# Selective scan of a fused layer: GpSimd makes the diagonals of B, ScalarE computes the decays in one run

## The chip, the cores and the metric

One Trainium2 chip. The kernel runs as one program on all 8 of its cores; each core takes 4 of the 32 sequences (256 tokens of 64 each, in two tiles of 128 tokens). The cores exchange nothing. The metric is the device time of the slowest core in microseconds. Before the change it is 301.88 us (median of 3 runs, 301.78 to 302.11).

## The reference

The layer is cross-attention with a context, then a selective scan, then self-attention with a mixture of experts. Each part adds to the residual x. Only the scan is changed:

```python
x = x + xattn(layernorm(x), ctx)
x = x + scan_layer(layernorm(x))           # this part
x = x + ffn(layernorm(x))                  # self-attention, experts

def scan_layer(x):                         # B, L, 256
    dt_low, B, C = split(x @ x_proj_w.T)   # 128, 16, 16 columns
    dt = softplus(dt_low @ dt_proj_w.T + dt_proj_b)
    A = -exp(A_log)                        # 256 x 16
    # for each of 16 states n and each of 256 channels d, along the sequence:
    #   h[d, n] = exp(dt[d] * A[d, n]) * h[d, n] + dt[d] * x[d] * B[n]
    #   y[d]    = sum over n of h[d, n] * C[n]
    return y + D * x
```

## The kernel before

The program is four blocks in a row: cross-attention, scan, self-attention, experts. In each block every engine has its own list of instructions, written out by hand, and waits on semaphores. Between two blocks all engines meet at a barrier, so a block begins when the last engine has ended the one before.

The scan works on batches. `Q` is 16: two token tiles (`first` is tile 0, `second` tile 1), for each the two halves of the channels (128 each), for each half 4 groups of 4 states. Batch q is tile q // 8, half q % 2, and states by (q % 8) // 2, so two batches after each other use the same 4 states. One batch is a 128 x 512 tile: 128 channels, 4 states, 128 tokens. It needs:

- ScalarE: `decay` = exp(dt * A), four activations with one per-partition scale each (L994), into a ring of 5 buffers.
- TensorE (`make_input`, L1080): `BX` = dt * x * B as a product of `UT` (dt * x with the tokens on the partitions) with the diagonals of B (`on_diagonal`: for each of the 4 states a 128 x 128 diagonal matrix that holds B[n] of each token). Into a ring of 3 PSUM banks.
- TensorE (`spread_c`, L1089): `CB`, C of the 4 states on all partitions, 2 PSUM banks.
- VectorE: the scan itself (L1037, `decay` and `BX` in, `state` out), and one batch later the product with `CB` (`read_out`, L1024, `cy` out).
- GpSimd: adds two halves of `cy` (L1063, `cs` out), for all but the last two batches, which VectorE adds (L1029).
- TensorE (`add_up`, L1096): `cs` times the identity, added up in PSUM to `Y`.

The diagonals of B are made by ScalarE before: 4 copies of the identity with a per-partition scale (`diagonals`, L981) for every second batch. They sit between the decays in ScalarE's list, since each pair of batches has its own.

Tile 1 is prepared within the scan block, between tile 0's batches: layer norm (moments, `deviation` on GpSimd, `normalise` on VectorE), a turn by TensorE (L201), a copy (`keep`, L206), the projection (`project`, L214 and L217), three copies (`low_rank`, L223 to L225), the split of B and C in three parts (`split`, L231 to L234), `expand` (L240), `magnitude` and `positive` (L247, L253), exponential and logarithm, `step_sizes` (L278, L280, giving dt and u = dt * x), a turn of u (L267) and its copy to `UT` (L272). Tile 0's preparation is done within cross-attention, up to u; its turn and its copy are the first work of the scan block. A is exp(A_log) at cross-attention's end on ScalarE (L522), and is negated by VectorE at the start of the scan (L1016).

Names that the text uses below: BX, CB, cy, cs, Y as above; M0 and M1 are PSUM banks for tile 1's preparation; RING is 3, the number of buffers of state, cy and cs.

## Time and profile before

| what | value |
|---|---|
| median of 3 runs | 301.88 us |
| the profiled execution | 301.73 us |
| its slowest core (core 2), first to last instruction | 299.7 us |
| spans of the 8 cores | 296.7 to 299.7 us |
| the scan block on core 2 | 117.8 to 157.1 us |
| TensorE, VectorE, ScalarE, GpSimd busy, share of the span | 87%, 61%, 63%, 48% |

The rows below are of core 2, the slowest. The span is the time between the first and the last instruction of the core, and the execution takes about 2 us more than that. PE is TensorE, PEld its weight loads, DVE VectorE, ACT ScalarE, POOL GpSimd, SP the engine that issues the loads. In a timeline row stand the start in us, the duration in us (of a group of instructions from the first start to the last end), engine, line, operation, the tiles written and read, and in brackets the idle time before it and who ended it. The buffer numbers are left out in profile rows: `ss_decay` is any of the five.

The shares of busy time are means over four blocks with different limits. What counts for this change is the scan block alone, so the rows are read from there.

### The profile page before, as it was taken

The numbers are of one execution on the slowest core, as the hardware profiler recorded it, in microseconds if no ns is written. First come the engines' busy times: TensorE is split into PE (matmuls) and PEld (weight loads), VectorE is DVE, ScalarE is ACT, GpSimd is POOL, SyncE is SP. The second block draws the span as 40 slices with busy tenths as digits, with TensorE's granted clock in tenths as the row PEclk, the third lists the DMA queues.
The fourth block names the chain that finished last, engine by engine and source line by source line (L and its number), as shares of the span: only waits on it lengthen the run. The fifth ranks groups of instructions, "written<-read, shape, count | busy, mean of one in ns | idle before, by whom it ended". The sixth has DMA issues, their size and how long they took to land. (4 is left out here: it accounts for less than half of the span.)

```text
span 299.7 us, 5536 instructions; the slowest of 8 cores (296.7 to 299.7 us)
## 1 busy us (share of the span) xinstructions
PE 261.1 (87%) x1902; PEld 234.3 (78%) x1902; DVE 182.2 (61%) x417; ACT 187.8 (63%) x595; POOL 145.0 (48%) x152
## 2 busy tenths in 40 slices
PE   5587988889879696888967999999998799999994
PEld 4476967879769585454547899999997689999993
DVE  3677876666697526688984444434443446776762
ACT  3467997787778475798912466555544476566631
POOL 3387595585674441134410376776556034344342
PEclk9869999999999799999999999999999999999999
DMA  5997962620272021100000203432334415563001
GB/s 143 318 328 259 153 173 72 191 76 0 70 209 73 0 71 37 36 2 0 0 0 3 70 2 79 120 81 93 105 107 137 129 54 163 167 190 116 2 1 35
DMA packets 9883, 28.96 MB, mean 97 GB/s; under 512 B 1184, under 2 KB 2592, under 8 KB 9632
## 3 DMA queue, kind: packets, MB, share of 16 engines
q1 hardware_dynamic: 9024, 26.16, 28.5%
q0 software_dynamic: 688, 2.39, 4.0%
q8 instruction: 15, 0.25, 0.3%
q14 instruction: 12, 0.10, 0.1%
q10 hardware_dynamic: 144, 0.07, 0.1%
HBM read 29.13 MB, written 0.26 MB: 98 GB/s over the span
## 5 line engine op out<-in xcount | busy, mean ns | idle before, releaser
L115 POOL TENSOR_TENSOR w_low<-w_raw,w_high 128x1024 fp32r<-128x1024 f32 (+1 forms) x23 | 51.4, 2234 | 14.7 <-ACT w_high L110 13.6
L110 ACT ACTIVATE w_high<-w_raw 128x1024 fp32r<-128x1024 f32 (+1 forms) x53 | 50.1, 947 | 5.4 <-DMA w_raw<-w_attn_dram 5.4
L1581 POOL TENSOR_TENSOR me_HH<-me_hw,me_HH 128x256 fp32r<-128x256 f32 x25 | 22.2, 888 | 38.1 <-ACT me_HH L1487 38.0
L115 DVE TENSOR_TENSOR w_low<-w_raw,w_high 128x768 fp32r<-128x768 f32 (+1 forms) x30 | 34.1, 1138 | 4.3 <-ACT w_high L110 4.2
L126 PE MATMUL sa_J<-sa_HT,w_high 128*128 128x256 f32 x128 | 24.7, 291 | 0.9 <-DVE sa_HT L1285 0.9
L1319 POOL TENSOR_TENSOR sa_PR<-sa_PR,sa_rinv 128x256 f32<-128x256 f32 x16 | 9.8, 613 | 30.2 <-DVE sa_rinv L1262 30.2
L1037 DVE TENSOR_TENSOR_SCAN ss_state<-ss_decay,ss_BX 128x512 f32<-128x512 f32 x16 | 19.4, 1215 | 5.0 <-ACT ss_decay L994 4.5
L126 PE MATMUL me_ACC<-w_high,me_HH 128*128 128x256 f32 x100 | 22.2, 285 | 0.2
L1487 ACT ACTIVATE me_HH<-me_hw 128x256 fp32r<-128x256 f32 x25 | 10.5, 418 | 18.1 <-DVE me_hw L1552 17.7
L126 PE MATMUL xa_J<-w_high,xa_XT 128*128 128x256 f32 (+1 forms) x60 | 19.6, 379 | 1.5 <-DVE xa_XT L544 0.9
L1063 POOL TENSOR_TENSOR ss_cs<-ss_cy 128x256 f32<-128x256 f32 x14 | 10.2, 725 | 21.9 <-DVE ss_cy L1024 21.8
L126 PEld LDWEIGHTS sa_J<-sa_HT,w_high 128*128 128x128 f32 x128 | 19.5, 189 | 1.1 <-DVE sa_HT L1285 1.1
L1209 ACT ACTIVATE sa_PR<-sa_S,sa_nmax 128x128 f32<-128x128 f32 x32 | 11.5, 363 | 14.1 <-DVE sa_nmax L1257 14.1
L994 ACT ACTIVATE ss_decay<-si_dt,A 128x126 f32<-128x126 f32 x64 | 19.3, 385 | 0.0
L126 PE MATMUL me_G<-me_HT,w_high 128*128 128x256 f32 x100 | 18.8, 281 | 0.4 <-ACT me_sg L1481 0.4
L126 PE MATMUL me_U<-me_HT,w_high 128*128 128x256 f32 x100 | 18.7, 279 | 0.0
L837 PE MATMUL xa_T<-ident,xa_PR 128*128 128x128 f32 x64 | 9.7, 279 | 9.7 <-POOL xa_PR L719 9.7
L1552 DVE TENSOR_TENSOR me_hw<-me_C,me_hu 128x256 f32<-128x256 f32 x22 | 9.3, 425 | 14.4 <-PE me_C L1610 14.3
L126 PE MATMUL sa_J<-sa_HT,w_low 128*128 128x256 f32 x64 | 17.9, 280 | 0.0
L126 PEld LDWEIGHTS me_ACC<-w_high,me_HH 128*128 128x128 f32 x100 | 16.9, 188 | 1.0 <-POOL me_HH L1581 0.5
L704 POOL TENSOR_TENSOR xa_t<-xa_t 128x512 f32<-128x512 f32 x8 | 16.2, 2019 | 3.1 <-DVE xa_t L555 3.0
L699 POOL TENSOR_TENSOR xa_qn<-xa_t,xa_rs 128x512 f32<-128x512 f32 (+1 forms) x16 | 15.2, 948 | 4.9 <-ACT xa_rs L429 3.3
(256 smaller groups left out, 852.4 us busy)
## 6 DMA issues: line engine op xcount, KB each, us to landing
w_raw<-w_attn_dram SPq DMA_DIRECT2D x28, 512.0 KB, 6.0
w_raw<-w_moe_dram SPq DMA_DIRECT2D x25, 384.0 KB, 3.8
sel_e<-sel_e_dram POOLq DMA_DIRECT2D x1, 1408.0 KB, 7.8
sel_bc<-sel_bc_dram POOLq DMA_DIRECT2D x1, 768.0 KB, 10.3
xa_ctx_raw<-ctxT_dram SPq DMA_DIRECT2D x2, 256.0 KB, 9.1
plain<-plain_dram SPq DMA_DIRECT2D x1, 324.0 KB, 17.1
X<-x_dram SPq DMA_DIRECT2D x2, 128.0 KB, 6.4
xa_tab<-rope_norm_dram SPq DMA_DIRECT2D x1, 256.0 KB, 7.8
```

The source lines that it names most:

```text
L110: act.activation(self.part(HI, j), self.raw(j), ACT.Copy).then_inc(self.rounded, 1)
L115: engine.tensor_tensor(self.part(LO, j), self.raw(j), self.part(HI, j), ALU.subtract).then_inc(self.ready(j)[0], 1)
L126: last = pe.matmul(out, lhs(a), rhs(b), start=start and (a, b) == THREE[0], stop=stop and (a, b) == THREE[-1], **kw)
L699: return pool.tensor_tensor(qn[s % 2][:, heads, :], t1[s % 2][:, heads, :], rs[s % 2][:, heads, None].broadcast_to([P, heads.stop - heads. ...
L704: pool.tensor_tensor(t1[s % 2][:, 0:4, :], t1[s % 2][:, 0:4, :], t2[s % 2][:, 0:4, :], ALU.add).then_inc(t_sum, 1)
L994: last = act.activation(decay[q % DECAY_RING][:, m, :, 1:], inputs[t].dt[:, half, :].rearrange("p (b l) -> p b l", l=LEN)[:, :, 1:], ACT.E ...
L1037: dve.tensor_tensor_scan(state[q % RING][:].rearrange("p m t -> p (m t)"), decay[q % DECAY_RING][:].rearrange("p m b l -> p (m b l)"), BX[ ...
L1063: pool.tensor_tensor(cs[q % RING][:], cy[q % RING][:, 0:2, :], cy[q % RING][:, 2:4, :], ALU.add).then_inc(cs_full, 1)
L1209: last = act.activation(PR[h % 2][:, t, :], S[h % 2][:, t * P:(t + 1) * P], ACT.Exp, bias=nmax[h % 2][:, t:t + 1], accum_out=rsum[h % 2][: ...
L1319: pool.tensor_tensor(PR[h % 2][:], PR[h % 2][:], rinv[h % 2][:, :, None].broadcast_to([P, NT, P]), ALU.mult).then_inc(pr_full, 1)
L1487: act.activation(HH[i % 2][:, HI], hw[i % 2][:], ACT.Copy).then_inc(hh_hi, 1)
L1581: pool.tensor_tensor(HH[i % 2][:, LO], hw[i % 2][:], HH[i % 2][:, HI], ALU.subtract).then_inc(hh_full, 1)
```

## The change

Where the diagonals are made: GpSimd makes them, one tensor_tensor of 128 x 512 for each pair of batches (the identity, repeated over 4 states, times B, spread along the row), instead of 4 activations. The first one is made at the end of cross-attention's block into a tile of its own, `first_diagonal`. The second and the third come at the start of the scan on GpSimd, around tile 1's `deviation`, and the others behind the adds of batches 0, 2, 4, 6 and 8. So the diagonal of batches 6 and 7 stands behind the add of batch 0.

What moves to cross-attention: the exponential of A to ScalarE, a step earlier; its negation to GpSimd, at the block's end; tile 0's turn of u (TensorE) and its copy to UT (ScalarE), at the block's end.

What moves within the scan: ScalarE computes the decays of batches 0, 1 and 2 at once, and the steps of tile 1's preparation stand one or two batches later (`keep` behind batch 2 instead of 0, `low_rank` behind 3 instead of 2, `magnitude`, `exponential` and `logarithm` behind 5 instead of 4, `keep_u` behind 7 instead of 6). On VectorE tile 1's `normalise` stands behind the first scan instead of ahead of it. TensorE makes the first two inputs ahead of the first two `spread_c`, and `expand` stands one batch later.

```diff
+    def diagonals(self, pool, out, states, full):
+        pool.tensor_tensor(out, self.tables["ident"][:][:, None, :].broadcast_to([P, len(states), P]),
+                           self.BT[:, states[0]:states[0] + len(states), None].broadcast_to([P, len(states), P]), ALU.mult).then_inc(full, 1)
...
 cross-attention, ScalarE
+                if s == TILE0_LAST + 1:
+                    act.wait_ge(tables["plain_in"], 16 * PLAIN_TABLES)
+                    act.activation(tables["A"][:], tables["alog"][:], ACT.Exp).then_inc(tables["a_exp"], 1)
...
             first.logarithm(act)
-            act.activation(tables["A"][:], tables["alog"][:], ACT.Exp).then_inc(tables["a_exp"], 1)
+            first.keep_u(act, scan_banks[0])
...
 cross-attention, GpSimd, at the end
+            pool.wait_ge(tables["ident_in"], 16)
+            pool.wait_ge(first.bc_first, 1)
+            pool.wait_ge(tables["a_exp"], 1)
+            pool.tensor_scalar(tables["A"][:], tables["A"][:], -1.0, None, ALU.mult).then_inc(tables["a_exp"], 1)
+            first.diagonals(pool, tables["first_diagonal"][:], list(range(WIDE)), tables["b_diagonal"])
...
 cross-attention, TensorE, at the end
+            pe.wait_ge(first.rz_full, 1)
+            first.turn_u(pe, scan_banks[0])
...
 scan
+    DIAGONALS_BEHIND = {0: 6, 2: 8, 4: 10, 6: 12, 8: 14}
...
 scan, ScalarE
-            diagonals(0)
-            first.keep_u(act, M[0], UT[0])
-            act.wait_ge(consts, 1)
+            act.wait_ge(tables["a_exp"], 2)
...
-                if q % KD == 0 and q + KD < Q and (q + KD) % PER_TILE:
-                    diagonals(q + KD)
-                if q == 0:
+                if q == 2:
                     second.keep(act, M[0])
-                if q == 2:
+                if q == 3:
                     second.low_rank(act, M[1])
-                if q == 4:
+                if q == 5:
                     second.magnitude(act, M[0])
                     second.exponential(act)
                     second.logarithm(act)
-                if q == 6:
-                    diagonals(PER_TILE)
-                    second.keep_u(act, M[1], UT[1])
+                if q == 7:
+                    second.keep_u(act, M[1])
...
 scan, VectorE
-            dve.wait_ge(tables["a_exp"], 1)
-            dve.tensor_scalar(A[:], A[:], -1.0, None, ALU.mult).then_inc(consts, 1)
...
-            second.normalise(dve)
...
                 if q:
                     read_out(q - 1)
+                else:
+                    second.normalise(dve)
...
 scan, GpSimd
             second.constants(pool)
+            diagonals(KD)
             second.deviation(pool)
+            diagonals(2 * KD)
...
                 pool.tensor_tensor(cs[q % RING][:], cy[q % RING][:, 0:2, :], cy[q % RING][:, 2:4, :], ALU.add).then_inc(cs_full, 1)
+                if q in DIAGONALS_BEHIND:
+                    diagonals(DIAGONALS_BEHIND[q])
...
 scan, TensorE
-            first.turn_u(pe, M[0])
-            for q in range(2):
-                spread_c(q)
             pe.wait_ge(first.xf_full, 2)
             for q in range(2):
                 make_input(q)
-            second.turn(pe, M[0])
+            for q in range(2):
+                spread_c(q)
...
+                if q == 0:
+                    second.turn(pe, M[0])
                 if q == 1:
                     second.project(pe, M[1])
-                if q == 2:
+                if q == 3:
                     second.expand(pe, M[0])
                     skip(1)
```

ScalarE's list at the start of the scan block, before. `si0` is tile 0's preparation, `si1` tile 1's, and `ss` the scan's own tiles:

```order
L981 ACTIVATE ss_on_diagonal0<-ident,si0_BT 128x128 [waits si0_bc_first]
L981 ACTIVATE ss_on_diagonal0<-ident,si0_BT 128x128 x3
L272 ACTIVATE ss_UT0<-ss_M0 128x256 [waits si0_filled]
L994 ACTIVATE ss_decay0<-si0_dt,A 128x2x63 [waits si0_dt_full,ss_consts]
L994 ACTIVATE ss_decay0<-si0_dt,A 128x2x63 x3
L981 ACTIVATE ss_on_diagonal0<-ident,si0_BT 128x128 [waits si0_bc_first]
L981 ACTIVATE ss_on_diagonal0<-ident,si0_BT 128x128 x3
L206 ACTIVATE si1_XF<-ss_M0 128x256 [waits si1_filled]
L994 ACTIVATE ss_decay1<-si0_dt,A 128x2x63 x4
L994 ACTIVATE ss_decay2<-si0_dt,A 128x2x63 x4
```

The same place in the changed kernel, from the last instruction of cross-attention on:

```order
L272 ACTIVATE si0_UT<-xa_J0 128x256 [waits si0_filled]
L311 UNCONDITIONAL_BRANCH
L995 UNCONDITIONAL_BRANCH [waits barrier_Pool_Activation_PE_DVE_SP_release]
L1005 ACTIVATE ss_decay0<-si0_dt,A 128x2x63 [waits si0_dt_full,a_exp]
L1005 ACTIVATE ss_decay0<-si0_dt,A 128x2x63 x3
L1005 ACTIVATE ss_decay1<-si0_dt,A 128x2x63 x4
L1005 ACTIVATE ss_decay2<-si0_dt,A 128x2x63 x4
L206 ACTIVATE si1_XF<-ss_M0 128x256 [waits si1_filled]
L1005 ACTIVATE ss_decay3<-si0_dt,A 128x2x63 x4
L223 ACTIVATE si1_BT<-ss_M1 128x16 [waits si1_filled]
L224 ACTIVATE si1_DL<-ss_M1 128x128
```

Three decay batches now stand in a row at the front, and no diagonals lie between them; the copy to UT0 is in the block before.

TensorE's list before, at the start of the scan block (`si0_u` is dt * x of tile 0):

```order
L267 MATMUL ss_M0<-ident,si0_u 128x128 [waits si0_u_full,diag_full,converted_in]
L267 MATMUL ss_M0<-ident,si0_u 128x128
L1089 MATMUL ss_CB0<-si0_BC,sel_bc 128x128 [waits si0_bc_full]
L1089 MATMUL ss_CB0<-si0_BC,sel_bc 128x128 x3
L1089 MATMUL ss_CB1<-si0_BC,sel_bc 128x128 x4
L1080 MATMUL ss_BX0<-ss_on_diagonal0,ss_UT0 128x512 [waits ss_b_diagonal,si0_xf_full]
L1080 MATMUL ss_BX1<-ss_on_diagonal0,ss_UT0 128x512 [waits ss_b_diagonal]
L201 MATMUL ss_M0<-ident,si1_xn 128x128 [waits si1_xn_full]
L201 MATMUL ss_M0<-ident,si1_xn 128x128
L1072 MATMUL ss_Y<-diag,si0_XF 128x128 [waits si0_xf_full]
L1072 MATMUL ss_Y<-diag,si0_XF 128x128
```

The same place in the changed kernel; the two turns of u are the last work of cross-attention's block:

```order
L267 MATMUL xa_J0<-ident,si0_u 128x128 [waits si0_u_full,si0_rz_full]
L267 MATMUL xa_J0<-ident,si0_u 128x128
L311 UNCONDITIONAL_BRANCH
L1081 UNCONDITIONAL_BRANCH [waits barrier_Pool_Activation_PE_DVE_SP_release]
L1096 MATMUL ss_BX0<-first_diagonal,si0_UT 128x512 [waits si0_xf_full,b_diagonal,diag_full,converted_in]
L1096 MATMUL ss_BX1<-first_diagonal,si0_UT 128x512 [waits b_diagonal]
L1105 MATMUL ss_CB0<-si0_BC,sel_bc 128x128 [waits si0_bc_full]
L1105 MATMUL ss_CB0<-si0_BC,sel_bc 128x128 x3
L1105 MATMUL ss_CB1<-si0_BC,sel_bc 128x128 x4
L1088 MATMUL ss_Y<-diag,si0_XF 128x128 [waits si0_xf_full]
L1088 MATMUL ss_Y<-diag,si0_XF 128x128
L1096 MATMUL ss_BX2<-ss_on_diagonal1,si0_UT 128x512 [waits b_diagonal]
```

The first product BX0 is the scan block's first instruction, with nothing of this block ahead of it. Tile 1's turn moved behind BX2.

GpSimd's list before, from the start of the scan block:

```order
L183 MEMSET si1_eps 128x1
L184 MEMSET si1_mhalf 128x1
L190 TENSOR_TENSOR si1_rstd<-si1_mv,si1_eps 128x1 [waits si1_mv_full,si1_var_full]
L192 TENSOR_TENSOR si1_rstd<-si1_rstd,si1_mhalf 128x1 [waits si1_var_full]
L1063 TENSOR_TENSOR ss_cs0<-ss_cy0 128x256 [waits ss_cy_full]
L1063 TENSOR_TENSOR ss_cs1<-ss_cy1 128x256 [waits ss_cy_full]
L1063 TENSOR_TENSOR ss_cs2<-ss_cy2 128x256 [waits ss_cy_full]
```

GpSimd's list in the changed kernel, from the end of cross-attention:

```order
L748 TENSOR_SCALAR A<-A 128x32 [waits a_exp,si0_bc_first,ident_in]
L276 TENSOR_TENSOR first_diagonal<-ident,si0_BT 128x512
L311 UNCONDITIONAL_BRANCH
L1059 UNCONDITIONAL_BRANCH [waits barrier_Pool_Activation_PE_DVE_SP_gather]
L183 MEMSET si1_eps 128x1
L184 MEMSET si1_mhalf 128x1
L276 TENSOR_TENSOR ss_on_diagonal1<-ident,si0_BT 128x512 [waits si0_bc_first]
L190 TENSOR_TENSOR si1_rstd<-si1_mv,si1_eps 128x1 [waits si1_mv_full,si1_var_full]
L192 TENSOR_TENSOR si1_rstd<-si1_rstd,si1_mhalf 128x1 [waits si1_var_full]
L276 TENSOR_TENSOR ss_on_diagonal2<-ident,si0_BT 128x512 [waits si0_bc_first]
L1077 TENSOR_TENSOR ss_cs0<-ss_cy0 128x256 [waits ss_cy_full]
L276 TENSOR_TENSOR ss_on_diagonal3<-ident,si0_BT 128x512 [waits si0_bc_first]
```

The diagonals stand in front of the adds, and the first of the block in front of `deviation`; `ss_on_diagonal4`, which waits for tile 1's B, stands ahead of the add of batch 3.

## Rows read from the trace of the kernel before

**Rows 1.** Waits, 117 to 157 us: waiter, releaser, total us, times, longest

```profile
DVE ss_state L1037 <- ACT ss_decay L994: 4.5, 3, 2.1
```

**Rows 2.** Timeline of VectorE: start us, duration us, engine, line, operation, tiles

```profile
117.07 0.42 DVE L595 TENSOR_TENSOR X<-xa_ACC,X 128x256 f32<-128x256 f32 x1
...
119.68 0.41 DVE L196 TENSOR_SCALAR si_xn<-X,si_mv,si_rstd 128x256 f32<-128x256 f32 x1 [1.00 <-POOL si_rstd L192]
120.61 1.22 DVE L1037 TENSOR_TENSOR_SCAN ss_state<-ss_decay,ss_BX 128x512 f32<-128x512 f32 x1 [0.51 <-PE ss_BX L1080]
...
128.76 1.22 DVE L1037 TENSOR_TENSOR_SCAN ss_state<-ss_decay,ss_BX 128x512 f32<-128x512 f32 x1 [2.07 <-ACT ss_decay L994]
...
130.60 0.28 DVE L231 TENSOR_TENSOR si_BC<-ss_M,si_BC 32x128 bf16<-32x128 f32 x1
...
131.55 1.22 DVE L1037 TENSOR_TENSOR_SCAN ss_state<-ss_decay,ss_BX 128x512 f32<-128x512 f32 x1
...
133.26 0.60 DVE L253 TENSOR_SCALAR si_rz<-ss_M,plain 128x128 f32<-128x128 f32 x2
133.78 1.21 DVE L1037 TENSOR_TENSOR_SCAN ss_state<-ss_decay,ss_BX 128x512 f32<-128x512 f32 x1
...
135.49 1.21 DVE L1037 TENSOR_TENSOR_SCAN ss_state<-ss_decay,ss_BX 128x512 f32<-128x512 f32 x1
...
152.25 1.21 DVE L1037 TENSOR_TENSOR_SCAN ss_state<-ss_decay,ss_BX 128x512 f32<-128x512 f32 x1
```

**Rows 3.** Timeline of ScalarE, end of cross-attention and scan

```profile
115.19 0.22 ACT L522 ACTIVATE A<-plain 128x32 f32<-128x32 f32 x1
117.78 1.28 ACT L981 ACTIVATE ss_on_diagonal<-ident,si_BT 128x128 f32<-128x128 f32 x4 [2.37 <-PEq L306]
...
127.08 0.18 ACT L223 ACTIVATE si_BT<-ss_M 128x16 f32<-128x16 f32 x1 [1.60 <-PE ss_M L217]
...
127.48 2.42 ACT L994 ACTIVATE ss_decay<-si_dt,A 128x126 f32<-128x126 f32 x8
...
130.97 0.59 ACT L247 ACTIVATE si_az<-ss_M,plain 128x128 f32<-128x128 f32 x2
...
132.36 2.42 ACT L994 ACTIVATE ss_decay<-si_dt,A 128x126 f32<-128x126 f32 x8
...
140.55 2.42 ACT L994 ACTIVATE ss_decay<-si_dt,A 128x126 f32<-128x126 f32 x8
...
144.05 2.42 ACT L994 ACTIVATE ss_decay<-si_dt,A 128x126 f32<-128x126 f32 x8
```

**Rows 4.** Timeline of TensorE in the scan's first batches

```profile
117.95 0.41 PE L267 MATMUL ss_M<-ident,si_u 128*128 128x128 f32 x2 [1.16 <-PEq L306]
...
119.38 1.98 PE L1080 MATMUL ss_BX<-ss_on_diagonal,ss_UT 128*128 128x512 f32 x4 [0.57 <-ACT ss_UT L272]
...
125.28 1.22 PE L214 MATMUL ss_M<-si_XF,plain 128*128 128x128 f32 x8
...
126.89 1.10 PE L1080 MATMUL ss_BX<-ss_on_diagonal,ss_UT 128*128 128x512 f32 x2
...
128.06 0.66 PE L1096 MATMUL ss_Y<-ident,ss_cs 128*128 128x128 f32 x4
128.56 0.61 PE L240 MATMUL ss_M<-si_DL,plain 128*128 128x128 f32 x4
```

**Rows 5.** GpSimd's groups by shape, whole span: count, busy us, mean ns, idle before

```profile
L1063 POOL TENSOR_TENSOR ss_cs<-ss_cy 128x256 f32<-128x256 f32 x14 | 10.2, 725 | 21.9 <-DVE ss_cy L1024 21.8
...
L699 POOL TENSOR_TENSOR xa_qn<-xa_t,xa_rs 128x512 f32<-128x512 f32 x8 | 8.6, 1070 | 3.8 <-ACT xa_rs L429 3.3
```

**Rows 6.** Line L704 alone: durations in ns, least, median, most

```profile
L704 POOL TENSOR_TENSOR xa_t<-xa_t x8: 1294/2140/2312, 14.9 to 88.8; 128x512 f32<-128x512 f32 x8
```

**Rows 7.** Timeline of GpSimd, last step of cross-attention

```profile
110.14 0.82 POOL L719 TENSOR_TENSOR xa_PR<-xa_PR,xa_rinv 128x384 f32<-128x384 f32 x1
```

**Rows 8.** 102 to 106 us: engines busy, granted clock, DMA share, GB/s

```profile
102.00:106.00 4.00, 4.00 (x16) 3.37 (x15) 0.78 (x2) 0.67 (x2) 0.00 (x0) 0.60 0.00 0
```

More of the change, by code:

```diff
@@ L166, in __init__ @@
         self.bc_left = k.sb("bc_left", [2 * DSTATE, P])
-        self.BT = k.sb("BT", [P, DSTATE])
+        self.BT, self.UT = k.sb("BT", [P, DSTATE]), k.sb("UT", [P, KD, P])
         self.az, self.rz, self.ez, self.lz, self.dt, self.u = (k.sb(n, [P, KD, P]) for n in ("az", "rz", "ez", "lz", "dt", "u"))
@@ L903, in _ @@
                 run(s)
+            pe.wait_ge(first.rz_full, 1)
+            first.turn_u(pe, scan_banks[0])
+WIDE = 4
 def load_tables(sp, tables, d):
@@ L949, in selective_scan @@
         state, cy = ([sb(f"{n}{j}", [P, WIDE, P]) for j in range(RING)] for n in ("state", "cy"))
-        UT, on_diagonal = [sb(f"UT{t}", [P, KD, P]) for t in range(NT)], [sb(f"on_diagonal{t}", [P, DSTATE, P]) for t in range(NT)]
+        on_diagonal = {j: sb(f"on_diagonal{j}", [P, WIDE, P]) for j in range(1, Q // KD)}
+        on_diagonal[0] = tables["first_diagonal"]
         cs = [sb(f"cs{j}", [P, 2, P]) for j in range(RING)]
@@ L956, in selective_scan @@
         Y = k.ps("Y", [P, NT, KD, P])
[L958 to L959 removed]
+        b_diagonal = tables["b_diagonal"]
+        cb_full, decay_full, bx_full, state_full, cy_full, cs_full, y_full, cs_dve = (
+            sem(n) for n in ("cb_full", "decay_full", "bx_full", "state_full", "cy_full", "cs_full", "y_full", "cs_dve"))
         def batch(q):
@@ L976, in _ @@
         def _(act):
-            def diagonals(q):
-                t, _, states = batch(q)
-                act.wait_ge(inputs[t].bc_first, 1)
-                for n in states:
-                    last = act.activation(on_diagonal[t][:, n, :], ident[:], ACT.Copy, scale=inputs[t].BT[:, n:n + 1])
-                last.then_inc(b_diagonal, 1)
-            diagonals(0)
-            first.keep_u(act, M[0], UT[0])
-            act.wait_ge(consts, 1)
+            act.wait_ge(tables["a_exp"], 2)
             for q in range(Q):
@@ L1053, in _, with diagonals @@
         def _(pool):
+            def diagonals(q):
+                t, _, states = batch(q)
+                pool.wait_ge(inputs[t].bc_first, 1)
+                inputs[t].diagonals(pool, on_diagonal[q // KD][:], states, b_diagonal)
             second.constants(pool)
+            diagonals(KD)
             second.deviation(pool)
+            diagonals(2 * KD)
             for q in range(ON_POOL):
@@ L1074, in make_input @@
             def make_input(q):
-                t, half, states = batch(q)
+                t, half, _ = batch(q)
                 pe.wait_ge(b_diagonal, q // KD + 1)
@@ L1079, in make_input @@
                     pe.wait_ge(state_full, q - BB_RING + 1)
-                pe.matmul(BX[q % BB_RING][:, :], UT[t][:, half, :], on_diagonal[t][:, states[0]:states[0] + WIDE, :], start=True, stop=True).then_inc(bx_full, 1)
+                pe.matmul(BX[q % BB_RING][:, :], inputs[t].UT[:, half, :], on_diagonal[q // KD][:], start=True, stop=True).then_inc(bx_full, 1)
             def spread_c(q):
@@ L1723, in perceiver_layer @@
             "plain": sb("plain", [P, sum(PLAIN_WIDTHS.values())]),
-            "A": sb("A", [P, KD, DSTATE]), "diag": sb("diag", [P, KD, P]),
+            "A": sb("A", [P, KD, DSTATE]), "diag": sb("diag", [P, KD, P]), "first_diagonal": sb("first_diagonal", [P, WIDE, P]),
+            "b_diagonal": whole.enter_context(nc.semaphore("b_diagonal")),
             "a_exp": whole.enter_context(nc.semaphore("a_exp")), "diag_full": whole.enter_context(nc.semaphore("diag_full")),
```

7 lines of the change are left out of this document (2 added, 5 removed).

## Prediction

> **What bounds the kernel now.** Start with the waits of the scan block (117 to 157 us), not with the page's shares of busy time, which mix four blocks. VectorE waited for ScalarE's decays three times, 4.5 us in all, once for 2.1 us [rows 1]. Then read VectorE's timeline [rows 2]: it runs scan (1.14 us to the next start) and product, and where nothing holds it one batch takes 1.71 us (133.78 to 135.49). The first scan starts at 120.61, the sixteenth at 152.25. The first step has no product in it (1.14), fourteen at 1.71 follow: 25.1 us, and 31.6 passed. Of the 6.5 between, tile 1's work on VectorE takes 0.95 (the split, 130.60 to 131.55) and 0.52 (`positive`, 133.26 to 133.78), the three waits are 4.5, and 0.5 is a slower pace.
>
> Then ScalarE's timeline [rows 3]. Four activations of a decay batch take about 1.2 us (2.42 for eight), four of the diagonals 1.28 (some 1.16 to the next start). Per pair of batches that is 2.42 plus 1.26 less overlap: the pairs at 140.55 and 144.05 lie 3.50 apart, 1.75 per batch. So ScalarE, not VectorE, sets the pace even in the smooth part, by 0.04 per batch, and where tile 1's preparation comes on top it falls behind. All eight diagonals are on ScalarE's path: some 9.3 us of its list.
>
> GpSimd has room: it waited 21.8 us for products in the adds [rows 5]. TensorE does product and CB in 1.17 and the two sums in 0.50 (126.89, 128.06, 128.56 in [rows 4]), 1.67 per batch: close to VectorE's 1.71, but below it.
>
> **The change part by part.** I follow the new lists in time, with durations from before.
>
> *Start of the block.* Cross-attention's block ends today with the residual at 117.49 (117.07 and 0.42); ScalarE starts the next at 117.78, TensorE at 117.95 [rows 2 to 4]. Now the block must also hold the turn of u and its copy. u is done at about 117.1 (the residual starts behind it); the turn takes 0.41, the copy I take from the nearest 128x256 operation, 0.41. That ends at some 117.95, so the block starts later by 0.5: ScalarE 118.25, TensorE 118.4. The end of the copy costs nothing else. Before, 1.43 us passed on TensorE ahead of BX0 (117.95 to 119.38); now BX0 is first. From BX0's start to the first scan it was 1.23. So the first scan starts at 119.63 instead of 120.61: 0.98 gained. Decay 0 is there at 118.25 plus 1.26, 119.5, just ahead.
>
> *What moved into cross-attention.* The exponential of A (0.22, [rows 3]) is now ahead of step 7's softmax exponentials. GpSimd's next work for TensorE there starts at 110.14, only when its own 2.4 us of weight work is over [rows 7], about 1.2 us after the reciprocal it needs; that hides the 0.22. Without that cover it would cost 0.1 to 0.2. The negation of A and the first diagonal follow on GpSimd at 111, 6 us ahead of need. Nothing is queued behind them but the barrier. Cost 0.
>
> *Price of a GpSimd diagonal.* The trace has none. The same form (128x512, multiplied by a column spread along the row) takes 1.07 [rows 5]; the add of two full 128x512 tiles took between 1.29 and 2.31 [rows 6]. I take 1.07, the nearest in form; 0.7 (the 128x256 add) is the lower bound, 2.31 the upper. At 1.07, two adds (0.73 each) and one diagonal are 2.5 per pair of batches against 3.42 on VectorE. Even at 1.9 it would keep up; at 2.31 a pair takes 3.77, and four such pairs could hold up the sums by 0.35 each, 1.4 us at most.
>
> *Start of GpSimd's list.* Memsets, a diagonal, then `deviation`: 118.4, 119.5, some 120.3. Now `normalise` stands behind the first scan (119.63 plus 1.14, 120.77), so GpSimd is not late; it takes 0.35 of VectorE between scans 0 and 1 that was ahead of scan 0 before. Scan 1 at 121.1, scan 2 at 122.8, scan 3 at 124.5. Decays 1 and 2 end at 120.7 and 121.9. `keep` then waits for the turn, which stands behind BX2: about 122.5. Decay 3 from 122.8 to 124.0. No wait for ScalarE up to here; before, there were two (3.4 us).
>
> *Tile 1's preparation.* TensorE, after CB2 (which waits for the product of batch 0, at 122.9), starts `project` at 123.4 and is done at 125.2 (125.28 to 127.08 before, [rows 3, 4]). `low_rank` runs to 125.7, decay 4 to 126.9, decay 5 to 128.0. VectorE: product 2 until 126.3, split to 127.25, scan 4 at 127.25: no wait. Now the new weak place: `expand` stands one batch later. From 125.0 TensorE does two batches' worth (1.67 each) before it, so starts it at 128.3, done 128.9; `magnitude` (0.59) ends at 129.5. VectorE has finished product 3 at 129.0 and stands at `positive` until 129.5: a new wait of 0.6. Scan 5 at 130.1. Queued behind it is only VectorE's own line.
>
> *Second half.* ScalarE's chain of three functions takes 1.39 (130.97 to 132.36), so decay 6 is there at 131.6, 0.2 ahead of scan 6 (131.8); decay 7 at 132.7 against 133.5. GpSimd makes dt and u from 130.4 to 132.0; TensorE turns u at 132.7, the copy is done at 133.4, BX8 at 134.6, decay 8 at 134.6; scan 8 wants them at 135.25. Slack 0.65. From there VectorE alone sets the pace: 1.71 each, scan 15 at 147.2 instead of 152.25.
>
> *Sum.* 152.25 less 147.2 is 5.0. Split by place: 1.0 at the start, 4.5 of waits for decays gone, 0.5 from the pace, against 0.35 for `normalise` and 0.6 at `positive`. Behind scan 15 the lists are as before, and the next blocks too. The profiled execution took 301.73 with a span of 299.7: it becomes 294.7 and 296.7. The median is 0.15 above that execution: 296.9.
>
> **A rule against the change.** VectorE scans and multiplies with one operand in PSUM, and the adds on GpSimd beside them have a mean of 725 ns [rows 5], while the 128x512 add in cross-attention, beside VectorE's weight work on two SBUF tiles, ran up to 2312 against 1294 [rows 6]. The Trainium skill, "SBUF — State Buffer", section "SBUF: two separate sides", states that VectorE with two SBUF inputs or in a two-port mode and GpSimd hold a shared port pair by turns, the later one blocked for the whole instruction. By that rule the diagonals beside scans stay free, as rows 5 show for the adds; if the scan counted as a two-input operation after all, we would have the last rival below.
>
> **Rivals.**
>
> *A: the new waits are larger.* The late `expand` and tile 1's u have little cover: 0.2 for decay 6, 0.65 for BX8. Should TensorE lose another batch there (1.67), by waiting for a product just missed, scan 5 and all behind it come 1.5 later: 298.4. For it: TensorE's 1.67 against 1.71 leaves it nothing to catch up with. Against: in the first batches it is ahead. Smaller forms of this give 297.5.
>
> *B: TensorE's clock.* Between 102 and 106 us the granted clock was 0.60 [rows 8] after TensorE had stood still, part of the time at 1.2 instead of 2.4 GHz. That cost about 1.6 us (0.4 of 4 us). If the earlier end of the scan lets one more such stretch fall into self-attention or the experts on the slowest core, 1.6 to 2 comes back: 298.7. Against: in the scan the clock held although TensorE waited more than it will.
>
> *C: ScalarE was not the bound.* If GpSimd's adds behind the diagonals, at 2.31, hold up the sums, the 5.0 shrinks by 1.4 to 2: 298.6. The idle 21.8 speaks against it.
>
> *D: slower.* If each of the seven diagonals of the scan holds VectorE off SBUF for its length, from 1.07 to 2.31, the block loses 7.5 to 16 us against 5.0 gained. Break-even is at 0.72 us per diagonal (5.0 / 7); at 1.07 it is 304.4, and that is the time I give it. The constant 725 ns of the adds beside the scans speaks against it.
>
> **How the numbers follow.** Forecast 0.74, A 0.11, B 0.07, C 0.03, D 0.03, no change of any sort (a cover that I missed) 0.02. The predicted time is the forecast's, 296.9. Its own range is 296.1 to 297.9: the copy at the block's end, the `positive` wait of 0 to 1.2, the step of 1.70 to 1.75. The range for 8 in 10 is 295.9 to 298.8, which takes in A, B and C for the most part. This kernel's measurement can tell 0.2% (0.6 us) from no change. Faster by more than that: 0.94. Within: 0.02. Slower: 0.04.
>
> **What would show it.** In the changed kernel's trace: the first scan about 1.0 us sooner, the waits of the scan for decays down from 4.5 to under 0.5; batches 8 to 15 at 1.71 to 1.72 a step, 12.0 from scan 8 to 15 instead of 12.2; a diagonal of about 1.05 us on GpSimd; `positive` idle for about 0.6; the sixteenth scan about 5.0 us sooner. The forecast is wrong if the scan then waits for BX (rival A), if a diagonal takes over 1.9, if scans lengthen from 1.22 beside diagonals (D), or if the block ends 5 us sooner and the total does not follow (B).

## The result and the profile after

The changed kernel takes 297.78 us (median of 5 runs) against 302.11 us for the kernel before; the medians lie 4.3 us apart. The ratio is 0.9843, with a 95% interval of 0.9817 to 0.9869: 4.7 us less (4.0 to 5.5). Timed a second time beside two variants the ratio was 0.9836 (0.9815 to 0.9858). The prediction was 296.9 us, 5.0 us less; the median lies 0.9 above it and inside the range of 295.9 to 298.8. Runs in which a die had a lower clock (323.18 us in the first series, 315.36 us and one of 326.19 us of the kernel before in the second) are in the medians and left out of the ratios.

The spans of the cores, with the slowest and the fastest core:

```profile
core 1: 292.8 us, clock 0.988
...
core 5: 295.6 us, clock 0.977
...
die 0 (median of its cores): 294.0 us, clock 0.983
die 1 (median of its cores): 294.6 us, clock 0.980
```

The slowest core is now core 5. What moved is in the scan block, and there all eight cores agree to 0.1 us, with one exception in the table. I use four marks on VectorE: the end of cross-attention's residual, the first scan, the sixteenth, and the last addition.

| us, on every core | before | changed | predicted |
|---|---|---|---|
| residual's end to first scan | 3.12 | 2.41 (2.50 on two cores) | 2.14 |
| first scan to sixteenth | 31.65 | 27.49 | 27.57 |
| sixteenth scan to last addition | 4.12 (4.63 on one core) | 4.12 | as before |

The timeline of VectorE in the changed kernel, core 5, which answers to [rows 2]:

```profile
117.61 0.42 DVE L603 TENSOR_TENSOR X<-xa_ACC,X 128x256 f32<-128x256 f32 x1
...
120.53 1.22 DVE L1042 TENSOR_TENSOR_SCAN ss_state<-ss_decay,ss_BX 128x512 f32<-128x512 f32 x1 [0.75 <-PE ss_BX L1096]
121.67 0.39 DVE L196 TENSOR_SCALAR si_xn<-X,si_mv,si_rstd 128x256 f32<-128x256 f32 x1
121.97 1.22 DVE L1042 TENSOR_TENSOR_SCAN ss_state<-ss_decay,ss_BX 128x512 f32<-128x512 f32 x1
...
128.16 1.22 DVE L1042 TENSOR_TENSOR_SCAN ss_state<-ss_decay,ss_BX 128x512 f32<-128x512 f32 x1
...
130.41 0.61 DVE L253 TENSOR_SCALAR si_rz<-ss_M,plain 128x128 f32<-128x128 f32 x2 [0.44 <-ACT si_az L247]
130.93 1.21 DVE L1042 TENSOR_TENSOR_SCAN ss_state<-ss_decay,ss_BX 128x512 f32<-128x512 f32 x1
...
136.06 1.21 DVE L1042 TENSOR_TENSOR_SCAN ss_state<-ss_decay,ss_BX 128x512 f32<-128x512 f32 x1
...
148.02 1.21 DVE L1042 TENSOR_TENSOR_SCAN ss_state<-ss_decay,ss_BX 128x512 f32<-128x512 f32 x1
```

The residual ends at 118.03, the first scan starts 2.50 later. Tile 1's `normalise` sits between the first two scans and takes 0.30 of the line (121.67 to 121.97). `positive` has waited 0.44 for `magnitude`. From the ninth scan (136.06) to the sixteenth (148.02) a batch takes 1.71. There is no wait for a decay any more where [rows 1] had 4.5 us.

ScalarE, which answers to [rows 3]:

```profile
118.29 0.38 ACT L272 ACTIVATE si_UT<-xa_J 128x256 f32<-128x256 f32 x1 [2.45 <-PE xa_J L267]
119.02 3.60 ACT L1005 ACTIVATE ss_decay<-si_dt,A 128x126 f32<-128x126 f32 x12 [0.35 <-PEq L311]
123.34 0.39 ACT L206 ACTIVATE si_XF<-ss_M 128x256 f32<-128x256 f32 x1 [0.72 <-PE ss_M L201]
...
126.03 0.18 ACT L223 ACTIVATE si_BT<-ss_M 128x16 f32<-128x16 f32 x1 [1.15 <-PE ss_M L217]
...
129.75 0.63 ACT L247 ACTIVATE si_az<-ss_M,plain 128x128 f32<-128x128 f32 x2 [0.90 <-PE ss_M L240]
...
131.18 2.42 ACT L1005 ACTIVATE ss_decay<-si_dt,A 128x126 f32<-128x126 f32 x8
```

Twelve activations in a row are the decays 0 to 2. ScalarE then waits itself: 0.72 for tile 1's turn, 1.15 for the projection, 0.90 for `expand`. The first two waits are harmless, for the decays that VectorE needs next are done; the third comes back as VectorE's wait of 0.44 at `positive`.

TensorE, which answers to [rows 4], and GpSimd:

```profile
117.84 0.41 PE L267 MATMUL xa_J<-ident,si_u 128*128 128x128 f32 x2 [0.51 <-DVE si_u L285]
119.32 1.96 PE L1096 MATMUL ss_BX<-first_diagonal,si_UT 128*128 128x512 f32 x4 [1.07 <-PEq L311]
...
129.10 0.61 PE L240 MATMUL ss_M<-si_DL,plain 128*128 128x128 f32 x4
```

```profile
119.03 1.04 POOL L276 TENSOR_TENSOR ss_on_diagonal<-ident,si_BT 128x512 f32<-128x512 f32 x1
120.03 0.19 POOL L190 TENSOR_TENSOR si_rstd<-si_mv,si_eps 128x1 f32<-128x1 f32 x1
...
120.84 1.03 POOL L276 TENSOR_TENSOR ss_on_diagonal<-ident,si_BT 128x512 f32<-128x512 f32 x1
```

The turn of u ends at 118.25, the copy at 118.67 (118.29 and 0.38), but BX0 starts only at 119.32. `expand` stands at 129.10. A diagonal on GpSimd takes 1.04.

### The profile page after: what moved, and what is told of

Its sections match the earlier page's. It is cut to its first block and busy times, and to the rows that moved or that the text cites. A ratio compares the mean times of both kernels' runs of the same rounds, so it can differ in the third digit from the quotient of the medians.

```text
span 295.6 us, 5514 instructions; the slowest of 8 cores (292.8 to 295.6 us)
## 1 busy us (share of the span) xinstructions
PE 260.4 (88%) x1902; PEld 235.8 (80%) x1902; DVE 180.9 (61%) x416; ACT 178.7 (60%) x563; POOL 152.3 (52%) x161
## 5 line engine op out<-in xcount | busy, mean ns | idle before, releaser
L115 DVE TENSOR_TENSOR w_low<-w_raw,w_high 128x768 fp32r<-128x768 f32 (+1 forms) x30 | 33.5, 1118 | 6.6 <-ACT w_high L110 6.5
L1042 DVE TENSOR_TENSOR_SCAN ss_state<-ss_decay,ss_BX 128x512 f32<-128x512 f32 x16 | 19.4, 1210 | 0.8 <-PE ss_BX L1096 0.8
L1273 DVE TENSOR_REDUCE sa_nmax<-sa_S 128x2 f32<-128x256 f32 x16 | 6.8, 425 | 17.6 <-PE sa_S L1367 17.6
L850 PEld LDWEIGHTS xa_T<-ident,xa_PR 128*128 128x128 f32 x64 | 7.0, 140 | 12.4 <-POOL xa_PR L727 12.4
```

The costliest lines, as they stand in the source:

```text
L115: engine.tensor_tensor(self.part(LO, j), self.raw(j), self.part(HI, j), ALU.subtract).then_inc(self.ready(j)[0], 1)
L850: mm = pe.transpose(T[bank][:, part * 256 + pair * P:part * 256 + (pair + 1) * P], PR[b][:, pair, col:col + P], ident[:])
L1042: dve.tensor_tensor_scan(state[q % RING][:].rearrange("p m t -> p (m t)"), decay[q % DECAY_RING][:].rearrange("p m b l -> p (m b l)"), BX[ ...
```

## The experiments

Eleven variants were run, and the changed kernel once more. Those with one profiled run are judged by the marks above, which repeat within 0.2 us from core to core, or fall into two groups where that is said.

**1. The diagonals alone.** The kernel before, with all diagonals on GpSimd and nothing else moved.

```diff
 scan, ScalarE
-            diagonals(0)
             first.keep_u(act, M[0], UT[0])
...
-                if q % KD == 0 and q + KD < Q and (q + KD) % PER_TILE:
-                    diagonals(q + KD)
 scan, GpSimd
             second.constants(pool)
+            diagonals(0)
             second.deviation(pool)
+            diagonals(KD)
+            diagonals(2 * KD)
...
+                if q in (0, 2, 4, 6, 8):
+                    diagonals(q + 6)
```

> The kernel before, with one part of the change alone: GpSimd makes all eight diagonals (the first at the start of the scan block, the others at the places of the change), and nothing else is moved. Measures: from the end of the residual to the first scan (before 3.12 us, changed 2.41), and from the first scan to the sixteenth (before 31.64, changed 27.49). My theory (ScalarE's list was the bound, the diagonals were its surplus): ScalarE loses 9.3 us of work, so first to sixteenth falls to 28.5 to 29.5, with a wait of some 1.3 us left ahead of scan 1, since decay 1 still stands behind tile 1's copy; the first scan 2.9 after the residual; total about 298.5 to 299.5. Rival 1 (the reordering on ScalarE is what gains, the diagonals matter little): first to sixteenth stays at 30.5 or more, total 300.5 or more. Rival 2 (the diagonals are all of it): 27.5, total 297.5.

Measured: ratio 1.0022 (0.9998 to 1.0046), median 302.75 us. No gain at all. First to sixteenth scan 31.03, the first scan 4.03 behind the residual: from the residual on 35.06 us, where the kernel before has 34.77. The theory missed, and what the first rival said of both numbers came (30.5 or more, 300.5 or more). ScalarE in this kernel, core 2:

```profile
118.76 1.27 ACT L986 ACTIVATE ss_decay<-si_dt,A 128x126 f32<-128x126 f32 x4 [0.18 <-DVE A L1005]
121.93 0.38 ACT L206 ACTIVATE si_XF<-ss_M 128x256 f32<-128x256 f32 x1 [1.90 <-PE ss_M L201]
122.21 2.42 ACT L986 ACTIVATE ss_decay<-si_dt,A 128x126 f32<-128x126 f32 x8
127.39 0.18 ACT L223 ACTIVATE si_BT<-ss_M 128x16 f32<-128x16 f32 x1 [2.77 <-PE ss_M L217]
```

ScalarE stands still for 1.90 us behind decay 0 and for 2.77 behind decay 2: it has nothing to do, yet VectorE waits for decays. The reason is the order. Behind decay 0 stands the copy that waits for TensorE's turn, behind decay 2 the three copies that wait for the projection, and the next decays stand behind them. TensorE's side of it:

```profile
121.45 0.44 PE L201 MATMUL ss_M<-ident,si_xn 128*128 128x128 f32 x2 [0.66 <-DVE si_xn L196]
...
125.36 0.40 PE L1090 MATMUL ss_CB<-si_BC,sel_bc 96*128 96x128 bf16 x4 [1.30 <-DVE ss_cy L1013]
125.59 1.22 PE L214 MATMUL ss_M<-si_XF,plain 128*128 128x128 f32 x8
```

The projection (L214) stands behind a CB that waits 1.30 us for VectorE's product, and that product comes only behind the scan that had waited for a late decay. So the three engines wait for each other in a ring.

VectorE and GpSimd in the same kernel:

```profile
117.74 0.98 DVE L1005 TENSOR_SCALAR A<-A 128x32 f32<-128x32 f32 x1
...
120.28 1.12 DVE L196 TENSOR_SCALAR si_xn<-X,si_mv,si_rstd 128x256 f32<-128x256 f32 x1 [1.00 <-POOL si_rstd L192]
121.32 1.21 DVE L1026 TENSOR_TENSOR_SCAN ss_state<-ss_decay,ss_BX 128x512 f32<-128x512 f32 x1
123.50 1.22 DVE L1026 TENSOR_TENSOR_SCAN ss_state<-ss_decay,ss_BX 128x512 f32<-128x512 f32 x1 [0.98 <-ACT ss_decay L986]
...
129.07 1.22 DVE L1026 TENSOR_TENSOR_SCAN ss_state<-ss_decay,ss_BX 128x512 f32<-128x512 f32 x1 [2.06 <-ACT ss_decay L986]
```

```profile
117.65 1.04 POOL L1047 TENSOR_TENSOR ss_on_diagonal<-ident,si_BT 128x512 f32<-128x512 f32 x1
...
120.21 2.08 POOL L1047 TENSOR_TENSOR ss_on_diagonal<-ident,si_BT 128x512 f32<-128x512 f32 x2
```

The waits for decays ahead of the second and fourth scan are still there (0.98 and 2.06). And two operations have grown. The negation of A takes 0.98 (0.18 before): it starts at 117.74, while GpSimd's diagonal runs from 117.65 to 118.69. `normalise` takes 1.12 (0.41 before, [rows 2]): GpSimd began two diagonals at 120.21, the first ending near 121.25. These two holds put the first scan back by 0.9 us. They also put tile 1's turn back, by at most the 0.66 that TensorE waited for `si_xn`, so the run may understate by that much what the load is worth at the start. The later waits are as long as in the kernel before, though.

**2. The order alone.** The changed kernel, with diagonals 2 to 8 back on ScalarE.

```diff
 scan, ScalarE
+                if q % KD == 0 and q + KD < Q and (q + KD) % PER_TILE:
+                    diagonals(q + KD)
+                if q == 6:
+                    diagonals(PER_TILE)
 scan, GpSimd
-            diagonals(KD)
             second.deviation(pool)
-            diagonals(2 * KD)
...
-                if q in DIAGONALS_BEHIND:
-                    diagonals(DIAGONALS_BEHIND[q])
```

> The changed kernel, with diagonals 2 to 8 back on ScalarE behind decays 0, 2, 4, 6, 8, 10 and 12 (and 6), where they were; the first stays with cross-attention's GpSimd, and all moves of tile 1's steps stay. My theory: ScalarE's list from decay 0 on is 16 x 1.165 + 7 x 1.165 + 2.35 of tile 1's steps, 29.1 us, plus some waits: first scan to sixteenth 29 to 30.5 (changed 27.49), pace in the second half back to 1.75 per batch, total 1.5 to 3 us above the changed kernel. Rival 1 (reordering gains): first to sixteenth 28 or less, total within 0.6 of the changed kernel. Rival 2 (only the diagonals): 31.6, total 4 above it.

Measured: ratio 0.9936 (0.9916 to 0.9955), first to sixteenth 29.7 to 29.9, first scan at 2.4 to 2.5. The theory's range holds. VectorE waits for decays again, here on core 3 between 116 and 155 us (waiter, releaser, total, times, longest):

```profile
DVE ss_state L1053 <- ACT ss_decay L1012: 1.5, 4, 0.7
```

With the new order the load of the diagonals is worth 2.3 us (29.8 to 27.5); with the old order it was worth 0.6 (31.6 to 31.0).

**3. The old order within the changed kernel.** GpSimd's diagonals and all moves across the blocks stay; tile 1's steps go back to their old places.

```diff
-                if q == 2:
+                if q == 0:
                     second.keep(act, M[0])
-                if q == 3:
+                if q == 2:
                     second.low_rank(act, M[1])
-                if q == 5:
+                if q == 4:
                     second.magnitude(act, M[0])
...
-                if q == 7:
+                if q == 6:
                     second.keep_u(act, M[1])
...
 scan, TensorE
-                if q == 3:
+                if q == 2:
                     second.expand(pe, M[0])
```

> The changed kernel, with tile 1's steps on ScalarE back behind decays 0, 2, 4 and 6 (instead of 2, 3, 5 and 7) and expand behind batch 2. GpSimd still makes the diagonals, so ScalarE has 28% less to do than before. Theory after the runs so far (what held the scan was the order, since each of tile 1's steps waits for a step of TensorE that itself waits for a VectorE product, and the next decays stand behind it; load alone was the smaller part): decay 1 comes some 2.9 us late and decay 3 some 2 us, first scan to sixteenth 31 to 33, at or above the 31.64 of the kernel before. Rival (my prediction's reading, ScalarE's load was the bound): 27 to 28.5.

Measured: first to sixteenth 33.2 on six cores and 34.4 on two, above the kernel before and a little above the theory's 31 to 33; the one run took 305.84 us beside 303.88. Its waits between 116 and 155 us (waiter, releaser, total, times, longest), core 3:

```profile
DVE ss_state L1042 <- ACT ss_decay L1005: 6.0, 3, 2.9
...
ACT si_UT L272 <- PE ss_M L267: 3.2, 1, 3.2
ACT si_XF L206 <- PE ss_M L201: 3.0, 1, 3.0
...
ACT si_BT L223 <- PE ss_M L217: 2.8, 1, 2.8
```

VectorE waits 6.0 us for decays while ScalarE waits 3.0, 2.8 and 3.2 us for TensorE. The waits ahead of the fourth scan (2.07) and the eighth (1.07) are the same on these six cores as in the kernel before and in experiment 1, to 0.02 us. So this part of the 4.5 us, 3.1, comes from the order, with the diagonals on ScalarE or without them. Only the wait ahead of the second scan differs: 1.36 before, 0.98 in experiment 1, 2.87 here. TensorE's turn now stands behind BX2 and so comes later than before; with tile 1's copy left behind decay 0 that is worse than the kernel before.

**4. The start of the block.** Three parts, one run each. First, tile 0's turn of u and its copy back in the scan block:

```diff
 cross-attention
-            first.keep_u(act, scan_banks[0])
-            pe.wait_ge(first.rz_full, 1)
-            first.turn_u(pe, scan_banks[0])
 scan
+            first.keep_u(act, M[0])
+            first.turn_u(pe, M[0])
```

> The changed kernel, with tile 0's turn of u and its copy back at the start of the scan block. My theory: the block starts 0.7 us sooner again (0.29 behind the residual instead of 0.99), but BX0 then waits for turn and copy: the first scan 2.6 to 2.8 us behind the residual (changed 2.41, before 3.12), so the move to cross-attention itself is worth 0.2 to 0.4, and the rest of the start's gain is that ScalarE has no diagonal ahead of the copy and TensorE no CB ahead of BX0. Rival (the move is all of the start's gain): 3.1. First to sixteenth unchanged, 27.5.

Measured: 2.57, and 27.49. Moving the turn and the copy across the barrier is worth 0.16 us, a little less than expected. The other 0.55 of the start's gain is left for what no longer stands ahead of the copy and of BX0; that is a difference, and no run takes those moves apart.

Second, the first diagonal in the scan block:

```diff
-            first.diagonals(pool, tables["first_diagonal"][:], list(range(WIDE)), tables["b_diagonal"])
...
             second.constants(pool)
+            diagonals(0)
             diagonals(KD)
```

> The changed kernel, with the first diagonal made at the start of the scan block by GpSimd, ahead of the second, instead of in cross-attention. My theory: BX0 waits for it, some 0.7 to 0.8 us (GpSimd starts 0.9 behind the residual, needs 0.1 of memsets and 1.04), and tile 1's deviation moves 1.0 us back, so VectorE waits for rstd at normalise: first scan 3.1 to 3.3 behind the residual, first to sixteenth 27.5 to 28.2. Rival (nobody waits for the first diagonal): 2.41 and 27.49 as in the changed kernel.

Measured: the first scan at 3.39 to 3.46, 0.98 later than in the changed kernel and a little above the 3.1 to 3.3 of the theory; first to sixteenth 27.49 on three cores, as there, but 29.1 on five. Those five have TensorE's granted clock down. Core 2, busy us by engine (PE, PEld, DVE, ACT, POOL), granted clock, DMA, GB/s:

```profile
118.00:121.00 3.00, 0.72 (x5) 0.31 (x3) 1.68 (x11) 1.39 (x5) 1.08 (x3) 1.00 0.04 12
122.00:124.00 2.00, 2.00 (x8) 0.82 (x7) 1.60 (x3) 1.59 (x6) 1.77 (x4) 0.61 0.20 80
```

TensorE had waited 1.97 us for the diagonal, behind some waiting at the end of cross-attention (the wait is 2.0 on all eight cores); its clock then went from 2.4 to 1.2 GHz for part of the stretch (0.61 in 122 to 124 us). The third scan waited 1.02 for BX2, and the block lost another 1.65. So on most cores the early first diagonal is worth up to 2.6 us, of which I had seen 0.7 to 0.8.

Third, the negation of A back on VectorE, beside GpSimd's second diagonal:

```diff
 cross-attention, GpSimd
-            pool.tensor_scalar(tables["A"][:], tables["A"][:], -1.0, None, ALU.mult).then_inc(tables["a_exp"], 1)
 scan, VectorE
+            dve.tensor_scalar(A[:], A[:], -1.0, None, ALU.mult).then_inc(tables["a_exp"], 1)
             second.moments(dve)
```

> The changed kernel, with the negation of A (tensor_scalar, 128x32, SBUF to SBUF) back on VectorE at the start of the scan, where GpSimd now makes a diagonal at the same time. Theory (a VectorE operation from SBUF to SBUF with one tensor waits until GpSimd's running instruction ends, as it took 0.98 instead of 0.18 us in the kernel with only the diagonals moved): the negation takes 0.9 to 1.0, the first decay starts 1.0 later than in the changed kernel, the first scan 3.3 to 3.5 behind the residual (changed 2.41). Rival (the 0.98 had another cause, and the place of the negation is free): it takes 0.18, first scan 2.4 to 2.6.

Measured: it takes 0.98, and the first scan is at 3.42. VectorE and GpSimd, core 7:

```profile
118.63 0.98 DVE L1022 TENSOR_SCALAR A<-A 128x32 f32<-128x32 f32 x1
```

```profile
118.53 1.04 POOL L276 TENSOR_TENSOR ss_on_diagonal<-ident,si_BT 128x512 f32<-128x512 f32 x1
```

And the same with GpSimd's `deviation` ahead of both diagonals:

```diff
 scan, GpSimd
-            diagonals(KD)
             second.deviation(pool)
+            diagonals(KD)
             diagonals(2 * KD)
```

> As the run before, but GpSimd does tile 1's deviation first and both diagonals behind it, so no GpSimd instruction runs beside the negation. Theory (GpSimd's instruction held it): the negation is back at 0.18, first scan 2.5 to 2.7 behind the residual; tile 1's normalise may now be held by a diagonal, up to 1.0 us, first to sixteenth 27.5 to 28.5. Rival: the negation stays at 0.9 or more, or normalise is at 0.4 whatever GpSimd does.

Measured: first scan at 2.61, first to sixteenth 28.12. Core 4:

```profile
117.68 0.18 DVE L1022 TENSOR_SCALAR A<-A 128x32 f32<-128x32 f32 x1
...
120.34 1.20 DVE L196 TENSOR_SCALAR si_xn<-X,si_mv,si_rstd 128x256 f32<-128x256 f32 x1
```

```profile
119.36 2.03 POOL L276 TENSOR_TENSOR ss_on_diagonal<-ident,si_BT 128x512 f32<-128x512 f32 x2
```

The negation is back at 0.18 with no GpSimd instruction beside it, and `normalise`, which now meets the diagonals, takes 1.20. So this operation, a tensor_scalar from SBUF to SBUF, waits for GpSimd's running instruction. Not every operation of VectorE in SBUF does. In the changed kernel on core 2 the moments of tile 1 run beside a diagonal and take the 0.42 and 0.18 us that they take without one:

```profile
117.18 0.43 DVE L177 BATCH_NORM_STATS2 si_stats<-X 128x6 f32<-128x256 f32 x1
...
117.65 0.18 DVE L180 BATCH_NORM_AGGREGATE si_mv<-si_stats 128x2 f32<-128x6 f32 x1
```

```profile
117.09 1.04 POOL L276 TENSOR_TENSOR ss_on_diagonal<-ident,si_BT 128x512 f32<-128x512 f32 x1
```

The changed kernel escapes the hold at both places: the negation is GpSimd's own, and `normalise` meets only the last 0.2 us of a diagonal (121.67 against 121.87; on most cores 0.3, which puts the second scan back by 0.06).

**5. GpSimd's load.** Five diagonals more than are used, each into a tile of its own.

```diff
                     diagonals(DIAGONALS_BEHIND[q])
+                    pool.tensor_tensor(spare[q][:], ident[:][:, None, :].broadcast_to([P, WIDE, P]),
+                                       first.BT[:, 0:WIDE, None].broadcast_to([P, WIDE, P]), ALU.mult)
```

> The changed kernel, in which GpSimd makes five diagonals more than are used (one copy into a spare tile behind each of the diagonals of batches 6 to 14), 1.04 us each, 5.2 us of work. My theory (GpSimd is covered and the scan and the product of VectorE, with one operand in PSUM, are not held up by it): scans stay at 1.21 to 1.22 us; per pair GpSimd has 2 x 0.73 + 2 x 1.04 = 3.54 against 3.42 on VectorE, so the sums slip a little: first to sixteenth 27.5 to 28.5. Rival (each GpSimd instruction holds VectorE off SBUF): scans or products lengthen, first to sixteenth 31 or more.

Measured: 27.49 on every core, to 0.01 us as in the changed kernel. The scans' mean is 1210 ns, the products' 665, the extra diagonals' 1038. The slip that the theory expected did not come. Neither the load on GpSimd nor a hold on VectorE's scans costs anything here.

**6. The wait that the change brought in.** `expand` back behind batch 2, `magnitude` left behind decay 5.

```diff
-                if q == 3:
+                if q == 2:
                     second.expand(pe, M[0])
```

> The changed kernel, with TensorE's expand (and the skip of tile 1) back behind batch 2 instead of 3; ScalarE's magnitude stays behind decay 5. My theory: magnitude waited 0.90 us for expand and VectorE's positive 0.44 for magnitude, so expand is the last of that chain; with it 1.6 us sooner, both waits go: first scan to sixteenth 26.9 to 27.1 instead of 27.49. Rival (the place of expand is hidden, BX5 or CB4 come late instead, since expand and skip now stand ahead of them): 27.5 or more.

Measured: 27.0 on every core. The wait at `positive` was the 0.44 seen, and it goes with its cause.

**7. TensorE's clock behind the scan.** The changed kernel's core 5, around the end of the scan:

```profile
148.00:152.00 4.00, 2.84 (x20) 2.27 (x20) 3.26 (x6) 0.00 (x0) 0.72 (x1) 1.00 0.00 0
152.00:156.00 4.00, 2.97 (x14) 2.90 (x14) 2.86 (x10) 0.89 (x4) 0.13 (x2) 0.59 0.01 4
```

The clock was full until 152 us and down to a mean of 0.59 in the next four. Four of eight cores show such a stretch at 150 to 157 us, against one before. The variant adds matmuls of no use in the gaps; `keep_warm` issues n products of the identity with itself, 128x128:

```diff
-            for q in (Q - 2, Q - 1):
+            for q, n in ((Q - 2, 2), (Q - 1, 1)):
+                keep_warm(pe, M[0], ident, n)
                 add_up(q)
+            keep_warm(pe, M[0], ident, 3)
```

The changed kernel beside it:

> The changed kernel itself, timed beside the two that follow. 297.0 to 298.0. In its profile above four of eight cores had TensorE's clock down to 0.50 for some 3 us around 150 to 156 us, against one core of eight before the change; if that is its habit, two to six cores show it again.

It took 297.59 us; four cores had the stretch again.

> The changed kernel, with six matmuls of no use (128x128) on TensorE in the gaps of the scan's tail: two ahead of the sums of batch 14, one ahead of those of batch 15, three behind them. Theory (the clock falls there because TensorE stands still in the tail, which now comes at another moment; it costs a core 0.4 to 0.9 us in self-attention's first steps): no core shows a clock under 0.99 between 146 and 158 us, and the ratio to the kernel before is 0.001 to 0.003 below that of the changed kernel. Rival 1 (the fall is not from the tail's gaps): it stays on some cores. Rival 2 (the slowest core is set by cross-attention's stretch at 100 us): the fall goes, the time does not move.

Measured: no core has a granted clock under 0.99 between 144 and 166 us. But the ratio is 0.9834 (0.9815 to 0.9854) against 0.9836: the fall goes and no gain in time is shown, as the second rival said. From the last addition to the first product of self-attention with its turned input (`sa_HT`) pass 5.76 us on every core with the clock held and 6.23 to 6.39 on every core with the stretch, in both profiles of the changed kernel. So the stretch costs a core 0.5 to 0.6 us there. Whether this reaches the slowest core cannot be told from these runs; the cores differ by over 2 us already at the end of cross-attention, where most have another such stretch near 100 us.

**8. Both.** The warm tail and the early `expand` together, the two diffs above.

> The changed kernel with both: the warm tail and expand behind batch 2. First scan to sixteenth 27.0 as measured with expand alone (27.49 in the changed kernel), and the clock held in the tail. Time 0.5 to 1.2 us below the changed kernel, 296.5 to 297; ratio to the kernel before 0.981 to 0.984. If the gains hide behind the slowest core's clock in cross-attention, it is within 0.3 us of the changed kernel.

Measured: 296.14 us, ratio 0.9807 (0.9785 to 0.9829), first to sixteenth 27.0, the clock held in the tail. It has the lowest ratio of those measured, 0.003 (0.9 us) below the changed kernel beside it, and comes out a little below what was expected. But the intervals of the two overlap (0.9785 to 0.9829 and 0.9815 to 0.9858), so the gain in the total is not shown; that in the scan block is.

## Why the prediction came out, and which steps did not

**The sum.** Inside a core, residual's end to sixteenth scan fell from 34.77 to 29.90: 4.87 us, where the prediction had 5.05. The total fell by 4.7 by the ratio (predicted 5.0), inside the range.

**The reading of the bound failed, though its number held.** The prediction said that ScalarE's load set the pace and that all eight diagonals were on its path, and booked 4.5 us of waits under that. The waits did go. But with the diagonals gone and the old order kept they stay at 4.1 (experiment 1), and in the changed kernel with the old places they are 6.0 (experiment 3). The table of the two parts shows it, first to sixteenth scan in us:

| | old order | new order |
|---|---|---|
| diagonals on ScalarE | 31.6 (before) | 29.8 |
| diagonals on GpSimd | 31.0 | 27.5 (changed) |

The order alone is worth 1.8, the load alone 0.6, both together 4.2. (The old-order cell with GpSimd's diagonals is the kernel before with one edit; the changed kernel with old places gave 33.2 and more. Both cells of the new order keep the changed kernel's start, which this mark leaves out.) Of the 0.6 only 0.2 is left from the second scan on; the rest is there because the first scan came later. What held the scan in the old order was that decays stood behind steps that wait for TensorE, which waits for VectorE. Only behind the new order is the load of the diagonals worth much, 2.3 us. In the smooth part the prediction was right about the load: a batch takes 1.75 with the diagonals on ScalarE (before and experiment 2), 1.71 without them (experiment 1 and changed). I had followed the new lists in time, where the order is contained, and so the sum came out. The sentence on the cause would have led to the wrong edit, that of experiment 1, which gained nothing; in that respect the good number was luck. [Rows 3] had the sign: `low_rank` at 127.08 with 1.60 us of idle time ahead of it, on an engine that I called the bound.

**The start of the block: 0.98 predicted, 0.71 measured.** The copy ends at 118.67, 0.64 behind the residual, where I had 0.46. ScalarE starts 0.35 behind the copy (I had 0.30), TensorE 0.57 behind it on six cores and 0.65 on two, where I had 0.45. The mechanism was right, the term mis-sized by 0.27, some 0.18 of it by the copy and the rest by TensorE's start.

**What moved into cross-attention: 0, measured 0.** From GpSimd's product at 110.14 [rows 7] to the residual's end pass 7.35 us on core 2, and the same to 0.02 us on every core before and after the change.

**`normalise`: 0.35, measured 0.30 to 0.36. `positive`: a wait of 0.6, measured 0.44** (0.38 on six cores), from the chain through `expand` as described; removing it gave 0.48.

**The price of a GpSimd diagonal: 1.07, measured 1.03 to 1.09.** The row of the same form was the right one to take: the sum of two whole tiles of that size took 1.29 at the least.

**The smooth part: 1.71 a batch, measured 1.71.**

**Rival A** (BX late): no scan waited for it behind the first. **Rival C** (GpSimd too slow): refuted by the doubled diagonals; its heading, that ScalarE was not the bound, was right of the old order, for another reason than the one worked out there. **Rival B** (clock) came in part: the stretch behind the scan is on four cores and not on one, and costs each 0.5 to 0.6 us, where the prediction had 1.6 to 2. **Rival D** (GpSimd holds VectorE): wrong for scans and products, right for what the prediction had not looked at, VectorE's two tensor_scalars from SBUF to SBUF at the block's start. The Trainium skill, "SBUF — State Buffer", section "SBUF: two separate sides", counts an operation of VectorE in a two-port mode among those that take turns with GpSimd, the loser waiting for the whole instruction. The runs agree if this tensor_scalar in fp32 runs in such a mode, which they cannot show by themselves: it takes 0.98 instead of 0.18 us, and 0.18 again without the neighbour. I had cited the rule and then applied it to the scan alone.

## What to carry to other kernels

In a hand-ordered list, an engine that someone waits for is not yet the bound: look at whether it idles itself, and at what stands between it and the work that is wanted. Put work that is ready ahead of steps that wait for another engine, and take load off after that; here each was worth little without the other. When work is given to GpSimd, look for VectorE's tensor_scalars in SBUF beside it, and keep TensorE's first product of a block free of waits.
